# A four-layer graph network on one core: the other nodes' attention term carried by two DMAs in place of TensorE

**Trace summary.** How to read it: one execution, slowest core, us unless ns; L and a number is a source line. 1 busy time by engine, 2 the same in 40 slices (tenths; PEclk the granted TensorE clock), 3 DMA queues, 4 the chain that set the end, 5 groups by cost and what they waited for, 6 DMA issues and landing times.

```text
span 1834.9 us, 39300 instructions
## 1 busy us (share of the span) xinstructions
PE 1765.2 (96%) x13188; PEld 1657.1 (90%) x13188; DVE 1678.6 (91%) x4736; ACT 1575.6 (86%) x3784; POOL 1035.8 (56%) x1457
## 2 busy tenths in 40 slices
PE   4899999999999999999999999999999999999994
PEld 3889999999999999999999999999999999999974
DVE  5899999999999999999999999999999999999872
ACT  4669988889988889988888988888988888998875
POOL 4445556665556665556665556665556665555554
PEclk8999999999999999999999999999999999999997
DMA  6100222202222201222210222211222210221010
GB/s 155 24 13 1 47 47 47 41 11 43 47 47 48 44 15 37 47 47 47 47 24 25 47 47 47 47 24 24 47 47 47 47 25 24 47 47 36 24 24 24
DMA packets 123142, 72.53 MB, mean 40 GB/s; under 512 B 71360, under 2 KB 122560, under 8 KB 122944
## 3 DMA queue, kind: packets, MB, share of 16 engines
q1 hardware_dynamic: 106048, 53.24, 12.5%
q0 software_dynamic: 16896, 16.78, 6.1%
HBM read 53.22 MB, written 16.78 MB: 38 GB/s over the span
## 4 chain that ended last, share of the span: by engine, by line
PE 56%; ACT 25%; DVE 14%; issue 4%; POOL 1%; DMA 1%; SPq 0%; POOLq 0%; DVEq 0%; ACTq 0%
PE ps L581 14%; PE ps L583 13%; PE ps L582 13%; ACT ht_hi L379 5%; DVE prob L534 5%; ACT prob L402 4%; PE ps L650 4%; PE ps L698 4%; ACT prob L406 4%; PE ps L701 4%; ACT h L383 4%; PE ps L617 3%; ACT ht_hi L386 2%; DVE edge L485 2%; DVE pl L570 2%
## 5 line engine op out<-in xcount | busy, mean ns | idle before, releaser
L336 POOL TENSOR_TENSOR ht_lo<-h,ht_hi 128x256 fp32r<-128x256 f32 x384 | 308.5, 813 | 455.5 <-ACT ht_hi L386 447.2
L583 PE MATMUL ps<-ht_hi,pl 128*128 128x256 f32 x1536 | 434.9, 283 | 0.0
L534 DVE CUSTOM_DVE_ANT_0 prob<-prob,pen 128x512 f32<-128x512 f32 x384 | 312.4, 825 | 11.6 <-ACT prob L402 11.5
L583 PEld LDWEIGHTS ps<-ht_hi,pl 128*128 128x128 f32 x1536 | 292.8, 191 | 0.0
L406 ACT ACTIVATE prob<-prob,neg_max 128x512 f32<-128x512 f32 x384 | 284.7, 749 | 2.2 <-DVE neg_max L534 2.2
L402 ACT ACTIVATE prob<-ps,h 128x512 f32<-128x512 f32 x384 | 271.7, 719 | 1.6 <-PE ps L642 1.2
L340 POOL TENSOR_TENSOR pl<-prob,edge 128x512 fp32r<-128x512 f32 x128 | 165.4, 1292 | 154.6 <-ACT edge L396 152.7
L581 PE MATMUL ps<-wg_hi,ht_hi 128*128 128x258 f32 x768 | 237.9, 310 | 4.6 <-DVE ht_lo L522 4.4
L582 PE MATMUL ps<-wg_lo,ht_hi 128*128 128x258 f32 x768 | 219.5, 286 | 0.0
L583 PE MATMUL ps<-wg_hi,ht_lo 128*128 128x258 f32 x768 | 219.5, 286 | 0.0
L379 ACT ACTIVATE ht_hi<-ps 128x512 fp32r<-128x512 f32 x320 | 191.2, 598 | 32.8 <-PE ps L617 32.6
(11 more groups left out here) (93 smaller groups left out, 5676.5 us busy)
## 6 DMA issues: line engine op xcount, KB each, us to landing
xs<-x SPq DMA_DIRECT2D x32, 512.0 KB, 3.9
prob<-adj POOLq DMA_DIRECT2D x32, 512.0 KB, 5.6
out<-xs SPq DMA_DIRECT2D x32, 512.0 KB, 3.8
pen<-pen SPq DMA_TRANSPOSE x128, 3.4
tprob<-L_gnn_a SPq DMA_DIRECT2D x2, 256.0 KB, 8.7
prob<-L_gnn_w_root SPq DMA_DIRECT2D x2, 256.0 KB, 13.4
prob<-L_gnn_w_rel SPq DMA_DIRECT2D x2, 256.0 KB, 10.2
tprob<-L_gnn_W SPq DMA_DIRECT2D x1, 256.0 KB, 4.0
```

Source lines behind the costliest of these rows:

```text
L336: pool.tensor_tensor(ht_lo[s][:, t, :], h[s][:, t, 0:D], ht_hi[s][:, t, 0:D].bitcast(F32), ALU.subtract).then_inc(whl_ready[s], 1)
L534: dve.tensor_tensor_reduce(prob[s][:, t, :], prob[s][:, t, :], penalties[s][:, t, :], -1.0, -LOWEST, ALU.add, ALU.min, neg_max[s][:, t:t + ...
L583: mm = pe.matmul(acc, ll, rh, start=False, stop=(j == len(pairs) - 1))
```

**Timings so far.**

- time, median of 3: 1838.43 us (1837.96 to 1838.47)
- profiled execution, its own time: 1837.15 us
- its span: 1834.9 us
- TensorE busy: 1765.2 us (96%)
- VectorE busy: 1678.6 us (91%)
- ScalarE busy: 1575.6 us (86%)
- GpSimd busy: 1035.8 us (56%)
- mean granted TensorE clock: 0.989

**Reference program.**

```python
# layer 0 (1 and 3 have the same form)
h   = jnp.maximum(_layernorm(x, axis=-1), 0.0)
Wh  = jnp.einsum('bnf,fo->bno', h, W)
src = Wh @ a[:F_out, 0]
dst = Wh @ a[F_out:, 0]                       # the other nodes' term
e   = leaky_relu(src[:, :, None] + dst[:, None, :], negative_slope=0.2)
scores    = jnp.where(adj > 0, e, NEG_BIG)
attention = softmax(scores, axis=2)           # layer 3: axis=1
x = x + relu(jnp.einsum('bij,bjo->bio', attention, Wh))
```

**Modification.** The step `ot` moves from TensorE to two DMAs. ScalarE's queue stores the column (4 x 128 values of 4 bytes) as a row in a tensor in DRAM (`oh`), and SP's queue loads this row to all 128 partitions of `tprob` (`ot`). `pr` reads `tprob` in SBUF, and the first `pd` waits for the copies of Wh, not for the four `pr`. The first `tp`, which writes the same bytes as `tprob`, waits for the four `pr`. The adjacency loads of slots 1 and 2 for their first elements move from the very start into the plan, and the preparation of the weights has other places. All plans are new; the planned period goes from 61.813 to 61.857.

```diff
+        others = nc.dram_tensor("others", [SLOTS, N], F32).ap()
 # SP
+                elif what == "ot":
+                    g = GAT_OF_LAYER[i]
+                    if i == 0 and n:
+                        sp.wait_ge(x_ready[s], 16 * n)
+                    elif i:
+                        sp.wait_ge(att_ps[s], 12 * n + 4 * g)
+                    sp.wait_ge(other_in[s], DMA * (6 * n + 2 * g + 1))
+                    sp.dma_start(tprob[s][:], others[s].rearrange("(o i) -> o i", o=1).to_broadcast([P, N])).then_inc(other_in[s], DMA)
 # GpSimd
-            for s in range(SLOTS - 1):
-                load_adj(s, 0)
+            load_adj(0, 0)
+                elif what == "la" and s in (1, 2):
+                    load_adj(s, 0)
 # ScalarE
+                elif what == "oh":
+                    act.wait_ge(wh_ready[s], 12 * n + 4 * g + 4)
+                    act.dma_start(others[s].rearrange("(q p) -> p q", p=P), h[s][:, :, OTHER],
+                                  allow_slow_non_contiguous=True)\
+                        .then_inc(other_in[s], DMA)
                 elif what == "pr":
-                    act.wait_ge(other_ps[s], 3 * n + g + 1)
+                    act.wait_ge(other_in[s], DMA * (6 * n + 2 * g + 2))
-                    act.activation(prob[s][:, t, :], ps[s][:, 0, :], ACT.Prelu, scale=1.0, alpha=SLOPE,
+                    act.activation(prob[s][:, t, :], tprob[s][:], ACT.Prelu, scale=1.0, alpha=SLOPE,
                                    bias=h[s][:, t, OWN:OWN + 1]).then_inc(leaky_ready[s], 1)
 # ScalarE, tp
-                    if t == 1:
+                    if t == 0:
+                        act.wait_ge(leaky_ready[s], 12 * n + 4 * g + 4)
+                    elif t == 1:
                         act.wait_ge(whl_ready[s], 12 * n + 4 * g + 2)
-                    elif t or i or n:
-                        act.wait_ge(att_ps[s], 12 * n + 4 * i + max(t - 1, 0))
+                    else:
+                        act.wait_ge(att_ps[s], 12 * n + 4 * i + t - 1)
 # TensorE
-                elif what == "ot":
-                    pe.wait_ge(wh_ready[s], 12 * n + 4 * g + 4)
-                    for q in range(T):
-                        mm = pe.transpose(ps[s][:, 0, q * P:(q + 1) * P], h[s][:, q, OTHER:OTHER + 1].to_broadcast([P, P]),
-                                          ident[:])
-                    mm.then_inc(other_ps[s], 1)
 # TensorE, pd, first of a layer
-                        pe.wait_ge(leaky_ready[s], 12 * n + 4 * g + 4)
+                        pe.wait_ge(wh_ready[s], 12 * n + 4 * g + 4)
 # one of the new places in the plans: layer 1, from the column's store to its first reader
+    ACT: 112.877:cp:1:3 112.878:oh:1:0 113.420:wh:1:3 117.753:pr:1:0 121.049:pr:1:1
+    SP:  0.000:lx:0:0 67.596:ot:0:0 117.753:ot:1:0 243.056:td:3:0 261.389:ot:3:0 307.972:ou:3:0
```

More of the change, by code:

```diff
@@ L19 @@
 GAT_OF_LAYER = {0: 0, 1: 1, 3: 2}
[L24 to L29, removed]
@@ L30 @@
-DVE_PREPARE = [(24.84, 'g0', 0), (31.88, 'g1', 0), (45.27, 'g3', 0)]
-POOL_PREPARE = [(48.20, 'lo3', 0), (51.87, 'cl', 0), (51.89, 'cl', 1), (51.91, 'cl', 2), (51.93, 'cl', 3)]
-PE_PLAN = """
[L33 to L41, removed]
+STARTS = [0.000, 61.857, 123.714, 185.571, 247.428, 309.285, 371.142, 432.999, 494.856, 556.713, 618.570,
+          680.427, 742.284, 804.141, 865.998, 927.855, 989.712, 1051.569, 1113.426, 1175.283, 1237.140,
+          1298.997, 1360.854, 1422.711, 1484.568, 1546.425, 1608.282, 1670.139, 1731.996, 1793.853,
+          1855.710, 1917.567]
@@ new lines @@
+PE_PREPARE = [(63.48, 'w1t', 0)]
+ACT_PREPARE = [(52.31, 'hi0', 0), (63.82, 'hi1', 0), (84.86, 'hi3', 0), (96.15, 'ch', 0), (96.17, 'ch', 1), (96.19, 'ch', 2), (96.21, 'ch', 3)]
+DVE_PREPARE = [(54.10, 'g0', 0), (84.84, 'g1', 0), (90.33, 'g3', 0)]
+POOL_PREPARE = [(82.57, 'lo3', 0), (102.23, 'cl', 0), (102.25, 'cl', 1), (102.27, 'cl', 2), (102.29, 'cl', 3)]
+PE_PLAN = """
+    54.950:tn:0:0 55.577:tn:0:1 56.996:vl:0:0 58.603:vl:0:1 60.871:vl:0:2 63.458:vl:0:3 81.581:tr:0:0
+    84.422:tr:0:1 84.973:pd:0:0 85.502:tr:0:2 85.966:pd:0:1 87.037:tr:0:3 87.230:pd:0:2 91.818:pd:0:3
+    97.810:tn:1:0 104.789:tn:1:1 107.678:vl:1:0 108.172:vl:1:1 109.797:vl:1:2 112.337:vl:1:3 121.381:tr:1:0
+    127.219:tr:1:1 129.398:pd:1:0 130.388:tr:1:2 132.801:pd:1:1 137.275:tr:1:3 139.364:pd:1:2 144.194:pd:1:3
+    148.129:tn:2:0 150.542:tn:2:1 151.622:wc:0:0 157.702:wc:0:1 160.880:wc:0:2 169.894:wc:0:3 174.488:ag:0:0
+    177.837:ag:0:1 178.860:ag:0:2 180.606:ag:0:3 187.797:tn:3:0 191.889:tn:3:1 197.267:wc:1:0 201.306:wc:1:1
+    207.243:wc:1:2 208.975:wc:1:3 218.448:ag:1:0 221.278:ag:1:1 226.791:ag:1:2 229.283:ag:1:3 236.923:tn:4:0
+    240.352:tn:4:1 241.880:vl:3:0 243.587:vl:3:1 248.447:vl:3:2 253.196:vl:3:3 294.972:pd:3:0 297.841:pd:3:1
+    298.004:pd:3:2 298.761:pd:3:3
@@ L42 @@
 """
 ACT_PLAN = """
[L44 to L58, removed]
+    55.648:hi:0:0 57.415:hi:0:1 59.788:cp:0:0 60.083:cp:0:1 61.440:cp:0:2 63.801:cp:0:3 63.881:oh:0:0
@@ new lines @@
+    71.268:wh:0:0 74.222:wh:0:1 74.398:wh:0:2 76.042:pr:0:0 76.043:pr:0:1 77.645:pr:0:2 78.958:ex:0:0
+    79.297:pr:0:3 80.096:wh:0:3 81.581:tp:0:0 83.209:ex:0:1 84.338:ex:0:2 84.454:tp:0:1 84.844:ex:0:3
+    85.070:ro:0:0 85.502:tp:0:2 86.429:ro:0:1 88.741:tp:0:3 89.138:ro:0:2 96.127:ro:0:3 103.181:hi:1:0
+    104.892:hi:1:1 108.372:cp:1:0 109.604:wh:1:0 109.660:cp:1:1 110.657:wh:1:1 112.263:cp:1:2 112.264:wh:1:2
+    112.877:cp:1:3 112.878:oh:1:0 113.420:wh:1:3 117.753:pr:1:0 121.049:pr:1:1 121.056:ex:1:0 121.250:pr:1:2
@@ new lines @@
+    121.869:pr:1:3 122.612:tp:1:0 123.510:ex:1:1 128.606:tp:1:1 128.773:ex:1:2 130.801:ex:1:3 131.512:tp:1:2
+    138.677:tp:1:3 148.600:hi:2:0 153.061:hi:2:1 155.038:yh:0:0 165.186:yh:0:1 168.778:yh:0:2 170.673:yh:0:3
+    179.467:cn:0:0 182.650:ce:0:0 185.648:cn:0:1 189.675:ce:0:1 190.652:hi:3:0 195.956:hi:3:1 202.699:yh:1:0
+    205.780:yh:1:1 208.447:yh:1:2 211.055:yh:1:3 228.385:cn:1:0 230.669:ce:1:0 231.384:cn:1:1 232.031:ce:1:1
+    236.890:nm:3:0 237.605:nm:3:1 239.465:hi:4:0 240.398:hi:4:1 245.928:cp:3:0 249.444:cp:3:1 251.568:cp:3:2
@@ L59 @@
+    253.196:cp:3:3 255.410:oh:3:0 268.774:pr:3:0 269.630:pr:3:1 270.430:ex:3:0 270.751:pr:3:2 271.183:hp:3:0
+    274.383:sc:3:0 275.004:ex:3:1 277.103:wh:3:0 277.403:hp:3:1 278.560:pr:3:3 284.600:sc:3:1 285.994:ex:3:2
+    286.096:wh:3:1 288.572:hp:3:2 288.637:sc:3:2 288.981:ex:3:3 289.421:wh:3:2 289.563:hp:3:3 289.604:sc:3:3
+    290.865:wh:3:3 296.177:on:3:0 296.849:ox:3:0 297.985:on:3:1 298.511:ox:3:1 298.810:on:3:2 299.027:ox:3:2
+    300.819:on:3:3 301.127:ox:3:3
 """
 DVE_PLAN = """
-    6.773:st:0:0 17.761:av:0:0 18.811:st:0:1 20.148:av:0:1 23.225:nm:0:0 24.834:nm:0:1 27.506:lo:0:0
@@ L62 @@
[L62 to L75, removed]
+    41.447:st:0:0 45.535:av:0:0 49.932:st:0:1 50.479:av:0:1 51.856:nm:0:0 52.848:nm:0:1 55.804:lo:0:0
+    57.502:lo:0:1 62.925:mk:0:0 65.737:mk:1:0 69.421:mk:2:0 76.470:qq:0:0 81.547:qq:0:1 82.488:iv:0:0
@@ new lines @@
+    83.865:qq:0:2 84.422:pl:0:0 84.801:qq:0:3 85.099:pl:0:1 85.966:iv:0:1 86.772:pl:0:2 86.826:iv:0:2
+    90.158:iv:0:3 90.310:pl:0:3 90.318:st:1:0 91.261:av:1:0 98.013:nm:1:0 99.906:st:1:1 102.035:av:1:1
+    103.433:nm:1:1 105.559:lo:1:0 107.604:lo:1:1 118.640:qq:1:0 121.049:qq:1:1 123.181:qq:1:2 124.312:iv:1:0
+    124.933:pl:1:0 125.271:iv:1:1 125.492:qq:1:3 130.367:pl:1:1 130.472:xo:1:0 132.678:pl:1:2 133.820:xo:1:1
+    137.913:st:2:0 141.922:av:2:0 142.335:iv:1:2 144.194:xo:1:2 144.195:pl:1:3 146.082:iv:1:3 146.768:xo:1:3
@@ new lines @@
+    147.061:st:2:1 147.861:av:2:1 148.207:nm:2:0 149.190:nm:2:1 151.621:lo:2:0 154.007:lo:2:1 159.552:yl:0:0
+    169.080:yl:0:1 172.774:yl:0:2 174.469:yl:0:3 175.691:dg:0:0 176.116:uu:0:0 177.837:dg:0:1 178.471:uu:0:1
+    178.897:dg:0:2 179.982:uu:0:2 181.282:dg:0:3 183.016:uu:0:3 184.422:cx:0:0 189.686:cx:0:1 193.392:lo:3:0
+    199.569:lo:3:1 207.243:yl:1:0 208.499:yl:1:1 210.502:yl:1:2 215.525:yl:1:3 223.653:uu:1:0 227.317:uu:1:1
+    231.165:uu:1:2 231.384:uu:1:3 231.745:cx:1:0 234.667:cx:1:1 235.849:st:3:0 236.263:av:3:0 236.600:st:3:1
@@ L76 @@
+    236.604:av:3:1 236.826:nb:3:0 237.475:nb:3:1 240.169:lo:4:0 240.670:lo:4:1 270.430:qq:3:0 271.142:qq:3:1
+    274.383:iv:3:0 277.437:qq:3:2 281.087:iv:3:1 286.566:iv:3:2 288.981:qq:3:3 289.669:iv:3:3 298.004:om:3:0
+    298.702:om:3:1 300.690:om:3:2 301.127:om:3:3
 """
 POOL_PLAN = """
-    17.568:la:0:0 23.225:rs:0:0 24.834:rs:0:1 41.618:wl:0:0 47.721:wl:0:1 48.754:wl:0:2 50.597:wl:0:3
-    65.280:ad:0:0 68.411:ad:0:1 68.888:ad:0:2 72.849:rs:1:0 73.307:ad:0:3 74.185:rs:1:1 89.708:wl:1:0
-    100.203:wl:1:1 102.379:wl:1:2 102.637:wl:1:3 120.228:rs:2:0 128.983:rs:2:1 197.241:ad:2:0 197.242:ad:2:1
@@ L81 @@
-    199.225:ad:2:2 199.226:ad:2:3 199.571:rs:3:0 201.647:rs:3:1 237.482:lp:3:0 246.267:lp:3:1 252.277:lp:3:2
-    253.033:wl:3:0 253.034:wl:3:1 254.017:wl:3:2 254.354:lp:3:3 257.756:wl:3:3 261.300:ad:3:0 263.273:ad:3:1
-    268.582:ad:3:2 271.032:ad:3:3
```

(10 more changed lines are left out.)

**Predicted.** The prediction took TensorE to bound the kernel: 1838 us less 42 for the transposes plus 16 for losses in the steady part and at both ends gives 1812 us, with a range of 1794 to 1846 us.

**Effect.** The edit cost 36.0% of the run time.

| | before | after |
|---|---|---|
| time, median of 6 | 1838.36 us | 2498.85 us (2493.48 to 2512.3) |
| ratio, 95% interval | | 1.360 (1.357 to 1.363) |
| span of the profiled execution | 1834.9 us | 2496.6 us |
| TensorE, VectorE, ScalarE busy | 96%, 91%, 86% | 75%, 68%, 64% |
| mean granted TensorE clock | 0.989 | 0.878 |

A forecast was written before the change was run, and what follows sets the result against it.

The forecast's parts named there:

- TensorE bounds the kernel: Steady stretch, 430 to 1680 us: TensorE is busy 1244.34 of 1250 us, so work leaving it shortens the time.
- 96 groups of transposes cost 42 us: TensorE, three layers, 32 batch elements: each group of four transposes costs 0.44 us; removing 96 saves 42 us.
- The pair of DMAs takes 6 to 8 us, as the nearest landings are 3.6 to 5.6: Row's store and load, chained: estimated 6 to 8 us from nearby landings, in place of 0.4 us.
- The order leaves about 5 us at layer 1, and ScalarE's idle time takes up most of the wait: Layer 1, before ScalarE's first read: about 5 us for the pair; ScalarE's roughly 6 us idle a period absorbs most waiting.
- The prediction's own way to a slower kernel: Layer 1: ScalarE waits 4 us or more each period, stretching it about 2 us, ending near 1856 us; slower 0.18.
- The loss in the steady part is 10 us: Steady part: small delays and waits for the row that no longer hide take back 10 us of the gain.
- At both ends about 6 us more: Start and end of the kernel: the pair's latency is exposed, about 6 us more; lighter first loads may give some back.

**Why the prediction was wrong.**

The prediction gave 1812 us (1794 to 1846); the kernel took 2498.85 us, 36% more than before, where 1.4% less was forecast.

The main cause is the store of the column of the other nodes' term into DRAM in 512 pieces of 4 bytes, the first of the two DMAs that bring the row. With only its pieces changed, to 128 of 16 bytes (the same 2 KB, the same waits, the same order), the kernel took 1937.03 us: 562 us of the 660 us lost hang on the number and size of the pieces (that store took other data, from one place in each partition). With the store left out and a load of other data kept it took 1884.72 us.

The store acts in two ways. It lands late itself: about 9 us from issue to semaphore, though its packets are out within the first 2 us, and against a median of 2.6 us in 128 pieces. And it holds up most other DMAs that are under way: with the store still there and the row's load replaced by one that doesn't wait for it, an unrelated load landed in 10.5 us, not 3.4, the adjacency loads in 11.2 and not 6.9, the transposes in 9.8 and not 3.7 (only the loads of the input x hardly changed, 4.0 and 3.8), and the kernel took 2239.02 us, 354 us more than without the store. How the 562 us divide between the two can't be read off exactly, since the runs that take one away move the other; with both DMAs kept and ScalarE not waiting for the row at all, 2048.26 us were left, but there the loads also waited for each other.

Point by point:

- "TensorE bounds the kernel": right for the kernel before (1244.34 of 1250 us busy).
- "96 groups of transposes cost 42 us", 1.3 us a period: not gained. In the new order, with the row on TensorE the kernel took 1893.46 us, and with only the load and no transposes 1884.72 us, so 9 us net. In the steady part the period, from one batch element to the next, fell by 0.8 us (56.7 to 55.9), but the 5th result came 8.3 us later. In that order TensorE waits for VectorE's normalization twice a period, 48 us in 1250, with or without the transposes. What they would give in the old order wasn't tried.
- "The pair of DMAs takes 6 to 8 us, as the nearest landings are 3.6 to 5.6": this is the step that failed, and the largest part of the loss comes from it. The pair took 14.4 us (9.15 and 5.22 us in one case). The landings that the estimate came from are of the adjacency loads (12.06 MB in 12144 packets, near 1000 bytes each) and of the transposes (0.26 MB in 1091 packets of one microsecond, near 240 bytes); neither of them has anything like pieces of 4 bytes, and the size of the pieces, at which the diff hints (`allow_slow_non_contiguous`), was not looked at. With 128 pieces the pair took 7.2 us on the chain (3.88 and 3.35), so the estimate fits that store and not this one.
- "The order leaves about 5 us at layer 1, and ScalarE's idle time takes up most of the wait": the order hid 6 to 7 us, but the wait came at layer 0 as well, which the prediction did not look at. ScalarE waited 7.9 us twice in each period, about 16 us where its whole idle time before was 6. The prediction's own way to a slower kernel, a wait of 4 us or more once a period, ending near 1856 us, had the right mechanism (ScalarE waits in order for the row) and a size that was far too small.
- "The loss in the steady part is 10 us": the period went from 54.7 to 74.2 us. The term left out two things altogether. One is the new order by itself: with the row on TensorE again and all else as after, the kernel was 1.031 times before, 57 us; a period took 56.7 us, so 2.0 us more, which agrees with the 2.2 us (48.3 / 22) that TensorE waited for VectorE's normalization in each. The other is that the store slows DMAs it has no tie to.
- "At both ends about 6 us more": too small as well. The store of the first result (the output of the first batch element) was issued at 280.0 us, where it was 194.1 before and 196.0 in the new order with the row on TensorE.
- The clock was not in the sum. Where TensorE ran dry (0.68 us busy in 5) the granted clock stood at 0.50 in the 6 us that followed, and products came every 0.21 us in place of 0.12. Its mean fell from 0.989 to 0.878, so each wait costs more than its length.

The sum as the runs have it, each beside the one before it: 1836.6 before; 1893.5 with the new order and start (+57); 1884.7 with the load in place of the transposes (-9); 1937.0 with a store of 128 pieces and the wait for it (+52); 2498.9 with 512 pieces (+562).

The Trainium skill, "DMA: Bandwidth & Descriptors", section "Specifications", gives 512 bytes as the smallest transfer at full rate and says that below this the DMA engine reads, modifies and writes; a slow tail behind packets of 4 bytes agrees with it, though no run here shows the mechanism, and pieces of 16 bytes, also under 512, landed in a median of 2.6 us. The Trainium skill, "DMA: Bandwidth & Descriptors", section "Queues, rings and completion order", says that a DMA engine's semaphore write lands only after every earlier write of that engine, across its queues. The late landings of unrelated DMAs (10.5 us against 3.4) fit this in part. In the trace of the kernel with the unrelated load its data was late too: SP's queue moved 82 packets from 1064 to 1066 us, 7.6 to 9.6 us after the load's issue, and 195 in the microsecond behind. So late semaphores alone don't explain it; what held the data up isn't shown.

**What to carry to other kernels.**

Before a DMA is priced by the landing of another one, count its pieces and look at their size: a column of one value per partition and tile went out one value at a time, and 2 KB in 512 pieces took about 9 us where 128 pieces took a median of 2.6. Such a store was also paid for by DMAs near it: with one that nobody waited for the kernel took 2239 us, without it 1885. And where an engine works in a fixed order and is 90% busy, compare the new latency with the gap that the order leaves; what is over is paid in each period, with the slower clock that follows on top.

**What the runs showed of the hardware.**

- A store to DRAM in 512 pieces of 4 bytes had its packets out within a microsecond (all 528 between 934 and 935 us) and completed over 7 us after them. Beside such stores another queue's load of 256 KB took a median of 10.5 us, not 3.4. A second such store, issued 4.7 us after the first with loads between them, showed its first packet 8 us after its issue.
- Placing the pieces side by side in DRAM (still 512 of them) shortened the store only from about 9 to 7.0 to 7.6 us; 128 pieces of 16 bytes brought it to a median of 2.6 us.
- ScalarE's instruction that issues the store took 0.37 us, 0.33 us with 128 pieces, and 0.52 us with 512 pieces side by side in DRAM, so that the issuing engine doesn't show how late the store lands.
- VectorE's normalization of the later layers, of one and the same shape, took 727 ns in the old order and 946 ns in the new one; the first layer's went the other way, from 609 to 409. What they meet on the way wasn't isolated.
